# A fourth tile looked up by matmul, a reordered packing, and earlier columns in a four-layer graph kernel

### What does this kernel compute?

```python
edge_index = jnp.stack([src, dst])
h = jnp.maximum(_layernorm(x, axis=-1), 0.0)
x = x + _L0_gnn_ref(h, edge_index, L0_gnn_W1, L0_gnn_b1, L0_gnn_W2, L0_gnn_b2)
h = jnp.maximum(_layernorm(x, axis=-1), 0.0)
x = x + _L1_gnn_ref(h, src, dst, edge_weight)
h = jnp.maximum(_layernorm(x, axis=-1), 0.0)
x = x + _L2_gnn_ref(h, edge_index, 0, L2_gnn_W_gcn, L2_gnn_W1, L2_gnn_b1, L2_gnn_W2, L2_gnn_b2)
h = jnp.maximum(_layernorm(x, axis=-1), 0.0)
x = x + _L3_gnn_ref(h, edge_attr_16, L3_gnn_W1, L3_gnn_b1, L3_gnn_W2, L3_gnn_b2, L3_gnn_root, edge_index)

# first layer, per edge: v(a, b) = W2 relu(W1 [a, b] + b1) + b2, F(v) = I - 2 v v' / |v|^2
F_s, F_d = householder(reflection(xs, xd)), householder(reflection(xd, xs))
L_sd = -jnp.einsum('eki,ekj->eij', F_s, F_d)
coef = deg_inv_sqrt[src] * deg_inv_sqrt[dst]
msg_s, msg_d = coef * (L_sd @ xd), coef * (L_sd.T @ xs)
out = relu(x - scatter_add(src, msg_s) - scatter_add(dst, msg_d))

# third layer (L2): h = x W', norm from the degrees
agg = jax.ops.segment_sum(h[row] * norm[:, None], col, num_segments=x.shape[0])
```

### Which lines change?

In the first layer PT goes from 3 to 4. The picked product (4 x 128 columns) now fills its PSUM bank, so the folded rows get a bank of their own, p_e; the hidden sums use p_a and p_b in turn, and the third and fourth wait for two relus. ScalarE packs the destination rows first, then the source rows, and signals; the rounding of the chunk before (parts0) and the copy of the roots, with the signal that frees the gather buffer, come behind that. A new semaphore from VectorE protects the packed destination rows. In the third layer VectorE builds all three of its columns ahead of the second mask, and TensorE makes the next chunk's first pick before the second fold.

```diff
-PT = {0: 3, 1: 6, 2: 12, 3: 4}
+PT = {0: 4, 1: 6, 2: 12, 3: 4}
...
-        part_b = sb("part_b", [EP, 3, C, CT], BF16)
+        part_b = sb("part_b", [EP, 4, C, CT], BF16)
...
-        p_hid0 = [p_a, p_b, p_e, p_a]
+        p_hid0 = [p_a, p_b, p_a, p_b]
...
-        p_folded0 = p_pick[0:EP, PT[0] * EP:PT[0] * (EP + CR)]
+        p_folded0 = p_e[0:EP, 0:PT[0] * CR]
...
                 def pack(i, s):
                     act.wait_ge(s_gat[0][s], (i + 1) * ((CT - PT[0]) * 16))
                     act.wait_ge(s_put_in[0], 2 * i + s + 2)
-                    nc.scalar.activation(packed[:, s, :, 0, :], gat[:, s, :, 0:C], ACT.Copy)
+
+                    act.wait_ge(s_xfree, 2 * i + s + 1)
+                    nc.scalar.activation(packed[:, s, :, 1, :], wide[:, bass.ds(i * (2 * CT) + s * CT, CT), :], ACT.Copy)
+                    nc.scalar.activation(packed[:, s, :, 0, :], gat[:, s, :, 0:C], ACT.Copy).then_inc(s_packed, 1)
+
+                def roots(s):
+
                     nc.scalar.activation(rs[:, s, :], gat[:, s, :, C], ACT.Copy).then_inc(s_gfree[0], 1)
-                    nc.scalar.activation(packed[:, s, :, 1, :], wide[:, bass.ds(i * (2 * CT) + s * CT, CT), :],
-                                         ACT.Copy).then_inc(s_packed, 1)
...
                     pack(i, s)
+                    if behind:
+                        parts0(chunk - 2, (0,))
+                    roots(s)
                     hidden0(s, chunk)
...
                 with act.Fori(0, PAIRS - 2) as j:
-                    parts0(2 * j + 1, (0,))
                     ahead0(j + 1, 1, 2 * j + 3)
-                    parts0(2 * j + 2, (0,))
                     ahead0(j + 2, 0, 2 * j + 4)
...
                 step(v.tensor_tensor(m[:, :, 1, :], xs, mt[:, :, 0, :], ALU.subtract), 9)
+                dve.sem_inc(s_xfree, 1)
...
                     keep_high(2, s, chunk, 0)
                     if more:
-                        columns(2, i_next, 1 - s, chunk + 1, (0, 1))
+
+                        columns(2, i_next, 1 - s, chunk + 1, range(B - 1))
                     keep_high(2, s, chunk, 1)
-                    if more:
-                        columns(2, i_next, 1 - s, chunk + 1, (2,))
                     keep_high(2, s, chunk, 2)
...
-                        pe.wait_ge(s_hs[0], i2 * 4 + 1)
+                        pe.wait_ge(s_hs[0], i2 * 4 + 2)
...
                     pick(2, s, chunk, 2)
-                    fold_unit(2, s, chunk, 1)
                     if more:
                         pick(2, 1 - s, chunk + 1, 0)
+                    fold_unit(2, s, chunk, 1)
                     fold_unit(2, s, chunk, 2)
```

More of the change, by code:

```diff
@@ L312, in gnn_program @@
         s_split0 = sem("s_split0")
+        s_xfree = sem("s_xfree")
         s_far0 = sem("s_far0")
@@ L920, in sorted_order @@
                 put_in0(1, 1)
+                act.sem_inc(s_xfree, 2)
                 pack(0, 0)
+                roots(0)
                 hidden0(0, 0)
@@ L925, in sorted_order @@
                 ahead0(0, 1, 1, behind=False)
-                parts0(0, (0,))
                 ahead0(1, 0, 2)
                 with act.Fori(0, PAIRS - 2) as j:
-                    parts0(2 * j + 1, (0,))
                     ahead0(j + 1, 1, 2 * j + 3)
-                    parts0(2 * j + 2, (0,))
                     ahead0(j + 2, 0, 2 * j + 4)
-                parts0(CHUNKS - 3, (0,))
                 ahead0(PAIRS - 1, 1, CHUNKS - 1, more=False)
```

### What does the profiler show before the change?

One profiled execution on the slowest core, in us unless ns is written; L12 is line 12 of the kernel. 1 busy time (PEld: TensorE's weight loads), 2 busy tenths in 40 slices (PEclk: granted clock), 3 DMA queues, 4 the chain that ended last, 5 costly groups with the idle time before them and its releaser, 6 DMA issues.

```text
span 3334.8 us, 55379 instructions
## 1 busy us (share of the span) xinstructions
PE 2691.4 (81%) x16042; PEld 2151.5 (65%) x16042; DVE 2674.5 (80%) x5692; ACT 1336.6 (40%) x2368; POOL 2236.7 (67%) x2308
## 2 busy tenths in 40 slices
PE   5608999999999606999999997888568888989882
PEld 5606887787877505989898884555335665666661
DVE  8856999798999739999999986888636888888883
ACT  0004665565665304666666663545202221212120
POOL 0167777777777367887777764556416777777774
PEclk8556999899999857999999998999758999989896
DMA  3031111111111122211111113434202121211111
GB/s 119 9 111 19 19 19 19 32 19 33 19 34 17 35 75 63 28 30 30 29 27 31 31 17 85 120 111 119 81 2 47 34 56 44 45 50 39 50 33 25
DMA packets 152637, 150.39 MB, mean 45 GB/s; under 512 B 61663, under 2 KB 134597, under 8 KB 149372
## 3 DMA queue, kind: packets, MB, share of 16 engines
q1 hardware_dynamic: 85628, 126.25, 12.7%
q0 software_dynamic: 66944, 23.48, 6.9%
HBM read 119.56 MB, written 30.02 MB: 45 GB/s over the span
## 4 chain that ended last, share of the span: by engine, by line
PE 24%; DVE 23%; POOL 23%; issue 19%; DMA 7%; ACT 3%; DVEq 1%; POOLq 0%; ACTq 0%; SPq 0%
POOL gat L665 18%; PE p_ends L1976 7%; DMA gat<-table,istage 5%; DVE prod L1519 3%; PE p_pair L2056 3%; PE p_pair L2178 3%; DVE stat_m L1169 2%; POOL last_rows L724 2%; DVE wide L1578 2%; DVE wide L1589 2%; DVE stat_m L1505 2%; POOL starts L714 2%; PE p_ends L2069 1%; DVE onehot L1078 1%; DVE onehot L1151 1%
## 5 line engine op out<-in xcount | busy, mean ns | idle before, releaser
L665 POOL DMA_INDIRECT gat<-table,istage x1750 | 1838.0, 1050 | 551.5 <-issue 459.1
L1976 PE MATMUL p_ends<-onehot,stat_m 128*112 128x448 bf16 x4000 | 944.6, 389 | 21.6 <-DVE onehot L1151 10.2
L1976 PEld LDWEIGHTS p_ends<-onehot,stat_m 128*112 128x112 bf16 (+1 forms) x4000 | 872.2, 305 | 74.5 <-issue 54.2
L1151 DVE TENSOR_SCALAR onehot<-iota_lo,lstage 128x448 bf16<-128x448 f16 x1000 | 333.9, 347 | 66.5 <-PE p_ends L1976 66.2
L860 ACT ACTIVATE hid<-p_pair,b1c 128x512 f32<-128x512 f32 x200 | 126.7, 684 | 496.1 <-PE p_pair L2316 496.1
L665 POOL DMA_INDIRECT gat<-table2f,istage x200 | 199.9, 999 | 150.8 <-ACT wide L983 97.9
L795 ACT ACTIVATE ea<-iota_lo,lstage 128x448 f16<-128x448 f16 x200 | 122.1, 658 | 294.2 <-PE p_ends L1976 229.3
L2056 PEld LDWEIGHTS p_pair<-w,hid 128*128 128x128 f32 x1600 | 204.1, 200 | 41.1 <-issue 40.2
L2178 PE MATMUL p_pair<-stat_m,tabs 112*112 112x512 f16 x800 | 195.1, 388 | 36.3 <-ACT stat_m L977 21.6
L2338 PE MATMUL p_pair<-w2t,hid 128*128 128x256 f32 x800 | 211.2, 410 | 9.7 <-DVEq L1873 9.5
L2056 PE MATMUL p_pair<-w,hid 128*128 128x32 f32 x1600 | 210.6, 282 | 0.0
(11 more groups left out here) (338 smaller groups left out, 5386.8 us busy)
## 6 DMA issues: line engine op xcount, KB each, us to landing
onehot<-digits_t SPq DMA_DIRECT2D x100, 336.0 KB, 3.8
gat<-table,istage POOLq DMA_INDIRECT x1750, 2.4
running<-wide SPq DMA_DIRECT2D x15, 1280.0 KB, 4.7
stat_m<-starts SPq DMA_DIRECT2D x10, 1600.0 KB, 6.4
onehot<-digits_t SPq DMA_DIRECT2D x50, 224.0 KB
stat_m<-digits_t SPq DMA_DIRECT2D x50, 178.5 KB
packed<-digits_t SPq DMA_DIRECT2D x25, 336.0 KB, 4.4
stat_m<-digits_t SPq DMA_DIRECT2D x25, 336.0 KB
```

The costliest lines, as they stand in the source:

```text
L665: pool.indirect_dma_start(row(s, t, d), None, table, bass.IndirectOffsetOnAxis(istage[:, s, d, t:t + 1], 0)).then_inc(landed[s], 16)
L1151: row = v.tensor_scalar(onehot_row(4, g, 0, k), iota_lo[0:EP, :], lstage[:, s, 0, t:t + 1], None, ALU.is_equal)
L1976: last = te.matmul(acc, masks[:, s, q, :, g * og + k], onehot_row(ring, g, d, k), start=False, stop=False, skip_group_check=True)
```

### How fast was the old version?

| what | value |
|---|---|
| time, median of 3 runs | 3335.1 us (3333.64 to 3335.51) |
| profiled execution: its time, its span | 3336.81 us, 3334.8 us |
| mean granted TensorE clock | 0.886 |
| busy over the span: PE, DVE, ACT, POOL | 2691.4, 2674.5, 1336.6, 2236.7 us |
| 260 to 1108 us (first layer's chunks): dots reductions L1267, one a chunk | x49 |
| the same: DVE idle before the one-hot rows L1151, waiting for PE L1976 | 65.0 us |
| the same: pick matmuls L2069 of 384 columns, fold matmuls L2077 | mean 349 ns (x384), mean 268 ns (x288) |
| the same: ScalarE's rounding L781, packing L890, roots L891, packing L892 | mean 673, 419, 229, 412 ns |
| third layer, starts of the eight-matmul picks L2178, one after another | 2083.30, 2085.26, 2087.22, 2089.64 us |
| third layer, ScalarE's column: L974, L977 | 1.58 us from 2086.03, 1.58 us from 2087.64 |

### What was predicted before the run?

The first layer was taken as bound by GpSimd's gathers and a close TensorE loop, the third by its pick-to-pick loop. Gains of 30 and 15 us sum to 45, from 3335 to 3290 us, range 3268 to 3312.

### What happened to the run time?

Faster: a run takes 1.1% less time than it did.

The changed kernel takes 3297.55 us (median of 4 runs, 3295.76 to 3299.88) against 3335.31 us beside it (3333.64 to 3337.33): a ratio of 0.9886, 95% interval 0.9871 to 0.9901, or 37.8 us less. The profiled spans are 3296.4 and 3334.8 us.

The account below looks back on a forecast made before the run.

Parts of the forecast that it names:

- 30 from the first layer: First layer: 16.75 us a chunk where it averaged 17.35, about 30 us less over 50 chunks.
- 15 from the third: Third layer: about 0.35 us less a chunk, 50 times, and less around the scans, 15 us in all.
- GpSimd would give way to the loop: First layer: one gather fewer takes GpSimd's 17.7 us pace to some 16.4 us, so the loop through TensorE takes over.
- the looked-up rows' arrival: First layer: what the chain of waits was said to run through later, once GpSimd is no longer ahead, repeating every 17.7 us.
- the earlier packing: First layer's loop: packing comes forward by the rounding (0.67 us) and the roots' copy (0.23 us), some 0.5 us after overlap.
- the wider lookup: First layer's loop: eight lookup matmuls of 512 instead of 384 columns on PE, 0.45 us more.
- two fold matmuls: First layer's loop: two more fold matmuls on PE, in series with the rest, 0.25 us more.
- the loop's 16.75 us: First layer: the expected time of a chunk, against a layer average of 17.35 us before.
- Moving the mask out of the way: Third layer: one mask leaves the 6.34 us loop from pick to next pick, saving about 0.35 us a chunk.
- ScalarE's column: Third layer: ScalarE's last column was to come 5.9 to 6.0 us after the previous first pick.
- TensorE's own 5.9 us: Third layer: PE's need per chunk after the change, 1.96 us for each of three picks with its fold.

### Why was the prediction right, and where its terms were off?

The forecast was 3290 us, 45 us less: 30 from the first layer and 15 from the third. Measured were 3297.55 us, 37.8 us less, inside the range of 3268 to 3312 us. Which limits would give way was right in both layers. That the first layer's 30 us came close is partly luck, as two misses cancelled.

**The main cause.** Some six tenths of the gain (22.8 of 38.4 us between the two traces) come from the first layer, and there from two edits that each gain nothing alone. Before, a chunk was held by two limits close together: GpSimd's 13 gathers (1,041 ns and 0.30 us of idle time each, one index copy: 17.7 us) and a loop through ScalarE and TensorE of 16.54 us. GpSimd set the layer's length: from 350 to 1108 us it waited 1.8 us in all for a buffer, and the stretches at 16.54 us only used up the lead that it had in gathered rows. The fourth looked-up tile alone moved the first limit and lengthened the loop to 17.19 us: 3341.55 us beside 3337.1, slower by 0.16%. The packing alone shortened the loop to 15.86 us and left GpSimd's pace: 3335.66 us, no change. Both together, with the third layer's edits beside them, brought the loop to 16.51 us with GpSimd level with it, and the stretch from the first to the last chunk went from 851.8 to 825.3 us. The rest of the gain is mainly the third layer's: its two moves alone took the kernel from 3337.1 to 3324.73 us.

**That GpSimd would give way to the loop was right.** ScalarE's wait for gathered rows went from 17.7 us to none. GpSimd itself now waits 20.1 us for its buffers, most of it in the first chunks. (The prediction called what ends last there the looked-up rows' arrival; the row that it cites, gat<-table, is the gathered rows'.) Its pace was forecast at 16.4 us and comes out at some 16.5, as a gather now takes 1,062 ns on average.

**Where the 26.5 us lie.** Twice in the kernel before, the last gather of a chunk landed 4.2 and 5.0 us after its issue, each time within 0.8 us of a store of running sums (issued at 605.85 and 784.09 us; that the store is the cause was not tried). TensorE stood idle 4.4 us, and then its clock was halved (the chain before: start us, us, what it ran through; the first line is a steady chunk):

```profile
456.55 1.30 PE p_ends L2069 x8
...
606.60 4.19 DMA gat<-table,istage
612.92 2.56 PE p_ends L2069 x8
...
783.86 4.99 DMA gat<-table,istage
```

The granted clock was 1.00 up to 608 us and 0.50 (1.2 GHz) from 612 to 620 us, and the eight lookup matmuls took 2.56 us instead of 1.30. Three intervals between dots reductions from 609 us on took 62.8 us and three from 788 us on 62.5, where three steady ones take 49.5; the changed kernel has 51.8 and 54.6 in their place. So 19 us of the 26.5 lie at these two places and 12 in the chunks at GpSimd's pace, while the first four chunks lose 4. The two late places are not a cost of their own: GpSimd went on gathering during them, and the next seven or eight chunks ran at 16.5 us on the lead that it had gained.

**The loop's terms were each a little too pessimistic.** The loop runs from ScalarE's squares through packing, transposes, lookup, hidden sums and second product to the next squares. Forecast were 0.5 us less by the earlier packing, 0.45 more by the wider lookup, 0.25 more by two fold matmuls, together 16.75 us. Read off as starts behind ScalarE's squares of the same chunk (one chunk of each trace):

| from the squares to | before us | after us |
|---|---|---|
| the transposes | 2.21 | 1.57 |
| the first hidden sums, behind the lookup | 4.10 | 3.85 |
| the fold | 11.70 | 11.48 |
| the scatter behind it | 12.37 | 12.37 |
| the next squares | 16.54 | 16.51 |

So the packing gave 0.64 us, the lookup took 0.39 and the fold 0.22. The packing gave back a little more than what PE's two additions cost. From the hidden sums to the fold it is 7.60 us before and 7.63 after, so the changed banks and the later wait for two relus cost next to nothing.

**The step that failed is the average.** The forecast set the loop's 16.75 us for all 50 chunks against a measured mean of 17.35 us (17.38 from dots reduction to dots reduction). The mean after is 16.84 us, not 16.51. About 8 us lie in two places where VectorE stands idle for 2.8 us with no releaser (at 643 and 811 us of the changed kernel's span; the same two waits are in the trace before), and about 8 us at the layer's two ends: the first four intervals take 10.7 us more than the steady period, the last three 2.4 less. A mean and a steady period were compared. The two misses point in opposite ways: with the measured 16.51 us the same sum would have given 42 us, 30 were forecast, and 26.5 came.

**A cost was left out.** The first dots reduction starts 3.7 us later (273.1 instead of 269.4 us). The kernel with the fourth tile alone has it at 272.8, the one with the packing alone at 268.9: it is the price of the fourth tile ahead of the first chunk. The granted clock from 230 to 300 us is 0.50 in both kernels, after 92 us without a matmul, and the eight lookup matmuls there take 3.65 us where they took 2.80: the addition is 0.85 us, twice the 0.39 us of the steady loop. The first four intervals behind it take another 4.1 us more (76.7 against 72.7). So the first layer's net gain is 22.8 us, against the 30 that were forecast.

**Third layer: the right loop, the gain a little too large.** Forecast were 15 us, by a chunk of 6.34 us going to 5.9 to 6.0; 12.0 came in the layer with the whole change. With the third layer's edits alone the kernel took 3324.73 us, 12.4 less, of which the trace has 9.4 in the layer. Moving the mask out of the way from pick to pick was right. ScalarE's column was named, beside TensorE's own 5.9 us, as what would come next, and it is what ends last: with that column put ahead of ScalarE's row copies the kernel took 3291.49 us, the chunk fell to 5.83 us and the layer by another 11.4 us. What was off is that both periods alternate, 6.34 and 6.53 us before, 6.02 and 6.26 after, so the gain a chunk is 0.3 us (means of 6.43 and 6.13) and not 0.35.

**The rest.** Another 4.0 us went behind the third layer, where nothing was edited, and the forecast had none there. In the six traces that stretch takes 939.9 to 946.9 us. Most of the 4.0 us (3.3) lie ahead of the fourth layer's first gather, where one group of 56 matmuls (start us, us; the kernel before, then the changed one) took

```profile
2490.60 10.60 PE p_pair L2295 x56
2455.44 7.78 PE p_pair L2301 x56
```

The granted clock was 0.50 from 2485 to 2501 us before and 0.68 from 2450 to 2458 us after. The kernel with the third layer's edits alone has the short form too, but the one with ScalarE's column moved as well has not, so it does not follow the edits as far as these traces show, and what decides it is open. The 4.0 us are not put down to the change.

The Trainium skill, in "Perfetto Trace Analysis", section "Identifying Performance Opportunities", tells to take the engine with the highest occupancy first (for TensorE it judges by other figures than the matmuls' busy time), and adds that a kernel can have several regimes. The second half fits this case better: GpSimd was busy 67% of the span, against 80% for VectorE, and yet its gathers were the chain that ended last in some four tenths of the first layer. The same section tells to find what each gap waits for, and the idle columns here do show the limit change hands. ScalarE waited for rows 17.7 us before, not at all after the change, and 40.7 us with the packing alone; GpSimd waited for ScalarE 4.9 us before, 20.1 after, and 67.9 with the fourth tile alone.

The Trainium skill's page "DMA: Bandwidth & Descriptors" puts the fixed cost of one DMA at about 2.0 us, mostly the write's confirmation. The trace agrees roughly: most gathers on the chain before land 2.3 to 2.8 us after their issue, one took 3.1, and the two late ones took 4.2 and 5.0. One such landing stands in the chain of each chunk before, yet GpSimd goes on issuing behind it, so it adds nothing to the period: 13 gathers and one index copy already make 17.7 us.

### What carries over to other kernels?

Where two limits lie within a few per cent, a test of one half of a change says little about the whole. Work moved from the engine that ends last to the loop behind it gains only as far as that loop stays shorter than the old pace. Here the loop at 17.19 us was next to the old mean of 17.38 and nothing came; with 0.64 us taken off it in the same step, against 0.61 added, 26.5 us came. After the change both limits lie near 16.5 us, so shortening one alone again should gain little; that was not run. Read both loops' periods from stretches where each ends last, and add to a steady period what the layer's mean has on top of it before multiplying by the number of chunks. Price work ahead of a loop at the clock granted there: the wider lookup cost 0.85 us ahead of the loop, at a granted clock of 0.50, and 0.39 us within it.

### What was not expected of the hardware?

Loops whose body holds two chunks show an alternation that follows the body, not the data. In the third layer after, ScalarE starts its column 0.48 us after the row copy in one chunk and 0.24 us in the next, and the chunk takes 6.26 or 6.02 us accordingly; with the column off the critical path both take 5.83 us. That the return to the loop's head causes it is only argued from its place.

VectorE stands idle for 2.8 us, with no releaser, twice in the first layer (5.5 us from 500 to 1000 us of the span in the kernel before, the changed one, the fourth tile alone and the packing alone). Both times TensorE's chain is delayed with it. The price differs: in the changed kernel TensorE idled 2.4 us at the first stop, the granted clock stayed at 1.00 and the chunks lost 3.0 us; at the second it idled 2.3 us, the clock was 0.56 to 0.59 from 816 to 824 us, and they lost 5.2 us. What causes the stops, and why the clock fell at only one of them, was not tried.
